# Local attention: probabilities turned by products with diagonals of reciprocal sums

**Profile.** How to read it: one execution, slowest core, us unless ns; L and a number is a source line. 1 busy time by engine, 2 the same in 40 slices (tenths; PEclk the granted TensorE clock), 3 DMA queues, 4 the chain that set the end, 5 groups by cost and what they waited for, 6 DMA issues and landing times. The chain is left out here.

```text
span 2295.4 us, 39353 instructions
## 1 busy us (share of the span) xinstructions
PE 2074.8 (90%) x12908; PEld 1548.1 (67%) x12908; DVE 1098.9 (48%) x4115; ACT 934.9 (41%) x2964; POOL 624.7 (27%) x560
## 2 busy tenths in 40 slices
PE   7999999686999999799989979879996899599998
PEld 4666577554666645466655568768885577499997
DVE  5776244365777732477754358712121455411111
ACT  3554132133677621277752134422221566233332
POOL 0677265422222200122210002313223022212222
PEclk9999899878999999999999979989998899699999
DMA  8600499864930020100000091111221801376662
GB/s 280 240 26 20 136 339 339 225 226 150 341 114 11 11 63 0 39 11 11 11 10 1 0 325 44 40 39 32 31 37 28 276 29 37 117 218 180 181 181 52
DMA packets 161358, 255.35 MB, mean 111 GB/s; under 512 B 37484, under 2 KB 123919, under 8 KB 160246
## 3 DMA queue, kind: packets, MB, share of 16 engines
q1 hardware_dynamic: 131734, 224.62, 28.4%
q0 software_dynamic: 29424, 28.21, 7.0%
HBM read 165.95 MB, written 101.04 MB: 116 GB/s over the span
## 5 line engine op out<-in xcount | busy, mean ns | idle before, releaser
L2720 ACT ACTIVATE m3e_ht<-m3e_h_bank,m3w_b 128x128 f32<-128x128 f32 x312 | 89.2, 368 | 189.8 <-PE m3e_h_bank L2692 189.8
L3325 ACT ACTIVATE la_probs<-la_probs,la_nb,la_invnorm 128x256 f32<-128x256 f32 x256 | 150.2, 594 | 0.2 <-DVE la_nb L3241 0.2
L2703 PE MATMUL m3e_y_bank<-m3w_w,m3e_ht 128*128 x624 | 141.0, 379 | 0.0
L917 POOL DMA_INDIRECT m_xbuf<-m0w_rows,m0w_slots x128 | 127.8, 998 | 41.3 <-issue 35.4
L2874 ACT ACTIVATE m2e_ht<-m2e_h_bank,m2w_b 128x270 f32<-128x270 f32 x128 | 62.3, 487 | 179.8 <-PE m2e_h_bank L2839 179.8
L2495 POOL DMA_INDIRECT m_sum<-m0e_y,m0e_dest x64 | 98.8, 1544 | 99.2 <-DVE m0e_y L2604 71.6
L2667 POOL DMA_INDIRECT out<-m3e_y,m3e_dest x39 | 60.3, 1547 | 240.0 <-DVE m3e_y L2755 238.0
L2703 PEld LDWEIGHTS m3e_y_bank<-m3w_w,m3e_ht 128*128 128x128 f32 x624 | 115.7, 190 | 14.1
L2814 POOL DMA_INDIRECT m_sum<-m2e_y,m2e_dest x48 | 70.2, 1463 | 200.5 <-DVE m2e_y L2922 195.0
L2732 DVE COPY m3e_xt<-m3e_turned_bank 128x256 f32<-128x256 f32 x39 | 16.6, 424 | 221.2 <-PE m3e_turned_bank L2680 221.2
L2839 PE MATMUL m2e_h_bank<-m2e_xt,m2w_w 128*128 128x270 f32 x512 | 122.4, 397 | 0.0
(11 more groups left out here) (502 smaller groups left out, 4818.0 us busy)
## 6 DMA issues: line engine op xcount, KB each, us to landing
m3w_w<-in_m_w SPq DMA_DIRECT2D x32, 1024.0 KB, 6.9
m0w_wgu<-in_m_gu SPq DMA_DIRECT2D x32, 768.0 KB, 10.3
m_xbuf<-all_zeros SPq DMA_DIRECT2D x38, 528.0 KB, 6.2
m2w_w<-in_m_w SPq DMA_DIRECT2D x16, 1024.0 KB, 12.5
m3e_w<-in_m_w SPq DMA_DIRECT2D x15, 1024.0 KB, 6.1
m0e_wd<-in_m_down SPq DMA_DIRECT2D x32, 384.0 KB, 11.0
m_xbuf<-all_zeros SPq DMA_DIRECT2D x16, 576.0 KB, 7.8
m0w_xb<-m_xbuf SPq DMA_DIRECT2D x32, 288.0 KB, 8.0
```

The costliest lines, as they stand in the source:

```text
L917: nc.gpsimd.indirect_dma_start(k.slot_buffers[m.name][0][:, :], bass.IndirectOffsetOnAxis(ahead.slots[:, t, i:i + 1], 0), ahead.rows[t % R ...
L2703: last = nc.tensor.matmul(y_ps[t % 2][0:R, 0:D], h_t[t % 2][:, c, :], ahead.w2[:, bass.ts(e, 1), c, :].rearrange("p o f -> p (o f)"), star ...
L2720: last = nc.scalar.activation(h_t[t % 2][:, 4 * half + i, :], h_ps[t % 2][half][:, i * R:(i + 1) * R], m.act, bias=ahead.b1[:, bass.ds(e * ...
L3325: last = nc.scalar.activation(probs[u][:, hh, :], probs[u][:, hh, :], ACT.Exp, bias=nb[u][:, hh:hh + 1], scale=inv_norm[u][:, hh:hh + 1], ...
```

**Starting point.**

| | before |
|---|---|
| median of 3 runs | 2297.58 us |
| the profiled execution, its span | 2297.21 us, 2295.4 us |
| PE / PEld busy over the span | 2074.8 / 1548.1 us (90% / 67%) |
| DVE, ACT, POOL busy over the span | 1098.9, 934.9, 624.7 us |
| the two local-attention blocks, roughly | 573 to 770 us and 960 to 1190 us |
| one step, from one output product (673.06) to the next (687.29) | 14.23 us |

**Computes.**

```
sim = jnp.einsum('bhwid,bhwjd->bhwij', bq, bk)      # 128 queries x 256 keys a window
sim = jnp.where(mask, -jnp.finfo(sim.dtype).max, sim)
attn = jax.nn.softmax(sim, axis=-1)
out = jnp.einsum('bhwij,bhwjd->bhwid', attn, bv)
...
x = x + o @ wo
```

**Change tried.** The transposes of the probabilities become products: the 64x128 block of probabilities is multiplied by a 64x64 diagonal matrix that holds the reciprocal sums of its queries, so that turning and normalising are one operation. GpSimd makes the diagonals (an identity times the reciprocals) in halves of four heads, in place of the spread copies. The turning of the spread reciprocals, VectorE's scaling of the outputs and one of the two output tiles are gone; ScalarE's copy writes the tile that the output product reads. VectorE takes the reciprocals in two halves. TensorE's turning, its product with the values and its scores are split into halves of four heads, with another order in the step.

```diff
-        spread = s.sb("spread", [P, LH, LD])
-        o, o_t = s.sb("o", [P, 4, P]), s.sb("ot", [P, 4, P])
+        eye, diag = s.sb("eye", [P, LD]), s.sb("diag", [P, LH, LD])
+        o_t = s.sb("ot", [P, 4, P])
...
-        mixed, inverted, spreading, inv_turned = s.steps("mixed"), s.steps("inverted"), s.steps("spreading"), s.steps("invturned")
-        o_copied, o_scaled, made, added = s.steps("ocopied"), s.steps("oscaled"), s.steps("made"), s.steps("added")
+        mixed, inverted, spreading = s.steps("mixed"), s.steps("inverted", *"13"), s.steps("spreading", *"13")
+        o_copied, made, added = s.steps("ocopied"), s.steps("made"), s.steps("added")
...
-                def spread_inv(t):
-                    pool.wait_ge(inverted.sem, inverted.at(t, "inverted"))
-                    pool.wait_ge(inv_turned.sem, inv_turned.at(t - 1, "invturned"))
-                    nc.gpsimd.tensor_copy(spread[:, :, :], inv[t % 2][:, :].unsqueeze(2).broadcast_to([P, LH, LD])).then_inc(spreading.sem, 1)
+                def spread_inv(t, j):
+                    h0 = 2 * (j - 1)
+                    pool.wait_ge(inverted.sem, inverted.at(t, f"{j}"))
+                    pool.wait_ge(p_turned.sem, p_turned.at(t - 1, f"{j}"))
+                    nc.gpsimd.tensor_tensor(diag[:, h0:h0 + 4, :], eye[:, :].unsqueeze(1).broadcast_to([P, 4, LD]),
+                                            inv[t % 2][:, h0:h0 + 4].unsqueeze(2).broadcast_to([P, 4, LD]), ALU.mult).then_inc(spreading.sem, 1)
+
+                def spread_low(t):
+                    spread_inv(t, 1)
+
+                def spread_high(t):
+                    spread_inv(t, 3)
 
                 def power_forward(t):
                     if t >= T - 2:
                         forward.power(pool, t - (T - 2))
 
-                every_step(T, (2, spread_inv), (0, power), (0, power_forward))
+                every_step(T, (2, spread_low), (2, spread_high), (0, power), (0, power_forward))
...
+                for q0 in (0, QH):
+                    nc.vector.tensor_copy(eye[q0:q0 + QH, :], k.ident[q0:q0 + QH, q0:q0 + QH]).then_inc(ready, 1)
...
-                def invert(t):
-                    dve.wait_ge(exped.sem, exped.at(t, "3"))
-                    dve.wait_ge(spreading.sem, spreading.at(t - 2, "spreading"))
-                    nc.vector.reciprocal(inv[t % 2][:, :], total[t % 2][:, :]).then_inc(inverted.sem, 1)
-
-                def scale_o(t):
-                    dve.wait_ge(o_copied.sem, o_copied.at(t, "ocopied"))
-                    dve.wait_ge(inv_turned.sem, inv_turned.at(t, "invturned"))
-                    dve.wait_ge(made.sem, made.at(t - 1, "made"))
-                    nc.vector.tensor_tensor(o_t[:, :, :], o[:, :, :], v_ps[:, :].rearrange("p (c n) -> p c n", c=4),
-                                            ALU.mult).then_inc(o_scaled.sem, 1)
+                def invert(t, j):
+                    h0 = 2 * (j - 1)
+                    dve.wait_ge(exped.sem, exped.at(t, f"{j}"))
+                    dve.wait_ge(spreading.sem, spreading.at(t - 2, f"{j}"))
+                    nc.vector.reciprocal(inv[t % 2][:, h0:h0 + 4], total[t % 2][:, h0:h0 + 4]).then_inc(inverted.sem, 1)
+
+                def invert_low(t):
+                    invert(t, 1)
+
+                def invert_high(t):
+                    invert(t, 3)
...
-                every_step(T, (2, maxima), (3, scale_o), (0, rope_q), (3, add), (0, norm_next), (0, norms), (2, invert), (0, rope_k), (0, forward_stats), steps=T)
+                every_step(T, (2, maxima), (2, invert_low), (0, rope_q), (3, add), (0, norm_next), (2, invert_high), (0, norms), (0, rope_k),
+                           (0, forward_stats), steps=T)
...
                 def copy_o(t):
                     act.wait_ge(mixed.sem, mixed.at(t, "mixed"))
-                    act.wait_ge(o_scaled.sem, o_scaled.at(t - 1, "oscaled"))
-                    nc.scalar.copy(o[:, :, :], c_ps[:, :].rearrange("p (c n) -> p c n", c=4)).then_inc(o_copied.sem, 1)
+                    act.wait_ge(made.sem, made.at(t - 1, "made"))
+                    nc.scalar.copy(o_t[:, :, :], c_ps[:, :].rearrange("p (c n) -> p c n", c=4)).then_inc(o_copied.sem, 1)
...
-                def score(t):
+                def score(t, half=None):
                     u = t % 2
                     if t < LAST:
-                        pe.wait_ge(p_copied.sem, p_copied.at(t - 1, "3"))
+                        pe.wait_ge(p_copied.sem, p_copied.at(t - 1, "1" if half == 0 else "3"))
                     else:
                         pe.wait_ge(p_copied.sem, p_copied.at(t - 2, "3"))
                         pe.wait_ge(maxed.sem, maxed.at(t - 1, "max3"))
                     pe.wait_ge(qk_copied.sem, qk_copied.at(t, "k"))
-                    for j0 in (0, 2):
+                    for j0 in ((0, 2) if half is None else (half,)):
                         for i in range(2):
                             for w, kt in enumerate((k_t[1 - u], k_t[u])):
                                 for j in (j0, j0 + 1):
...
                                     if i == 1 and w == 1:
                                         last.then_inc(scored.sem, 1)
 
-                def turn_p(t):
+                def score_low(t):
+                    score(t, 0)
+
+                def score_high(t):
+                    score(t, 2)
+
+                def turn_p(t, banks=(0, 2)):
                     if t == LAST - 1:
                         pe.wait_ge(maxed.sem, maxed.at(LAST, "max3"))
                     if t == LAST:
                         pe.wait_ge(p_copied.sem, p_copied.at(LAST - 1, "3"))
-                    for j0 in (0, 2):
+                    for j0 in banks:
                         pe.wait_ge(exped.sem, exped.at(t, f"{j0 + 1}"))
+                        pe.wait_ge(spreading.sem, spreading.at(t, f"{j0 + 1}"))
                         for i in range(4):
                             for w in range(2):
                                 for half in range(2):
                                     q0, c0 = QH * half, (2 * i + w) * QH
-                                    last = nc.tensor.transpose(score_ps[j0 + half][:, c0:c0 + QH], probs[t % 2][q0:q0 + QH, 2 * j0 + i, w * P:(w + 1) * P],
-                                                               k.ident[q0:q0 + QH, q0:q0 + QH])
+                                    last = nc.tensor.matmul(score_ps[j0 + half][:, c0:c0 + QH], probs[t % 2][q0:q0 + QH, 2 * j0 + i, w * P:(w + 1) * P],
+                                                            diag[q0:q0 + QH, 2 * j0 + i, :], start=True, stop=True, skip_group_check=True)
                                     if i == 3 and w == 1:
                                         last.then_inc(p_turned.sem, 1)
 
-                def mix(t):
-                    u = t % 2
+                def turn_low(t):
+                    turn_p(t, (0,))
+
+                def turn_high(t):
+                    turn_p(t, (2,))
+
+                def mix(t, chunks=range(4)):
                     pe.wait_ge(v_copied.sem, v_copied.at(t, "vcopied"))
                     pe.wait_ge(copied.sem, copied.at(min(t + 2, T - 1), "copied"))
                     pe.wait_ge(o_copied.sem, o_copied.at(t - 1, "ocopied"))
-                    for c in range(4):
+                    for c in chunks:
                         if c % 2 == 0:
                             pe.wait_ge(p_copied.sem, p_copied.at(t, f"{c + 1}" if t < LAST else "3"))
                         for w in range(2):
...
                                 p0 = LD * (hh % 2)
                                 last = nc.tensor.matmul(c_ps[p0:p0 + LD, c * P:(c + 1) * P], v[(t - 1 + w) % 4][:, hh * LD:(hh + 1) * LD],
                                                         probs_t[:, hh, w, :], start=w == 0, stop=w == 1, skip_group_check=True)
-                    last.then_inc(mixed.sem, 1)
-
-                def turn_inv(t):
-                    pe.wait_ge(spreading.sem, spreading.at(t, "spreading"))
+                    if 3 in chunks:
+                        last.then_inc(mixed.sem, 1)
+
+                def mix_low(t):
+                    mix(t, (0, 1))
+
+                def mix_high(t):
+                    mix(t, (2, 3))
+
+                def output(t):
+                    pe.wait_ge(o_copied.sem, o_copied.at(t, "ocopied"))
                     pe.wait_ge(added.sem, added.at(t - 1, "added"))
                     pe.wait_ge(v_copied.sem, v_copied.at(min(t + 2, T - 1), "vcopied"))
                     for c in range(4):
-                        last = nc.tensor.transpose(v_ps[:, c * P:(c + 1) * P], spread[:, 2 * c:2 * c + 2, :].rearrange("p h e -> p (h e)"), k.ident[:, :])
-                    last.then_inc(inv_turned.sem, 1)
-
-                def output(t):
-                    pe.wait_ge(o_scaled.sem, o_scaled.at(t, "oscaled"))
-                    for c in range(4):
```

(35 more changed lines are left out.)

**Outcome.** Run time went up by 3.5%.

The kernel after takes 2376.46 us (median of 10 runs, 2364.99 to 2384.11), beside 2297.95 us for the kernel before in the same session: a ratio of 1.0346, 95% interval 1.032 to 1.0372. It is slower by 78.5 us. The profiled execution has a span of 2374.4 us.

A forecast was written before the change was run, and what follows sets the result against it. TensorE's instruction time was taken to bound the 32 local-attention steps: 2.4 us for turning plus 0.2 for shape changes less 0.6 saved gives 2.0 us a step, 64 us in all, so 2362 us, range 2318 to 2388.

The forecast's parts named there:

- TensorE is the limit: Local-attention steps: TensorE busy 14.17 of 14.23 us at clock 1.00, VectorE and ScalarE with 3 to 4 us slack.
- Twice the instructions: Turning of probabilities: 32 transposes of one instruction each become float32 products of two each, 64 a step.
- The pace of the loads: Turning products: weight loads, not the 64 moving columns, set about 0.055 us an instruction; about 3.6 us, 2.4 more.
- The changes of shape: TensorE's step: the split into halves adds some changes of tile shape, estimated at 0.2 us.
- The saving: TensorE's step: 0.6 us less, from the reciprocals' turning (0.50) and the wait for VectorE's scaling (about 0.1).
- No new wait for the diagonals: Ahead of the turning: GpSimd's diagonals and VectorE's reciprocals are ready before TensorE needs them; no new wait expected.
- The two ways out: Alternatives for the turning products' price: as cheap as transposes, near 2285 us, or pace halved, about 2320 us.
- The way to a faster kernel: Turning products cost no more than transposes, one instruction each: near 2285 us; faster by over 1% had chance 0.03.
- The way to about 2320 us: Turning products: 64 moving columns halve the pace, so they cost 2.3 us; about 2320 us, no separate chance given.

**Why the prediction held.**

**The main cause.** A product with a diagonal costs TensorE far more than the transpose that it replaces, and TensorE is what limits the step. The 32 transposes of a step took 1.14 us; the products are 64 instructions and take 3.86 us, 2.72 us more, in 32 steps 87 us. With the transposes put back alone, and everything else of the change left in (the outputs stay unnormalised), the kernel took 2288.39 us, a ratio of 0.9996 to the kernel before, where the change has 1.0346; the two local-attention blocks took 502.6 us together, 502.8 before and 588.3 with the change. The prediction was 2362 us with a range of 2318 to 2388; measured were 2376.46 us. The mechanism was right; three of its sizes and one statement on waits were not.

**TensorE is the limit.** The prediction said so from 14.17 us busy in a step of 14.23. It held: the step grew by 2.75 us, and the parts of TensorE's own timeline account for all of it, although VectorE's work fell by 0.65 us.

**Twice the instructions.** The prediction read from the score products, 16 of them in 32 instructions, that a float32 product becomes two instructions and a transpose one. The profile of the kernel after has 2048 instructions where there were 1024.

**The pace of the loads.** It said that narrow moving data would not help, since the weight loads set the pace, and took 0.055 us an instruction, 3.6 us for the 64. Inside a group that held: 32 products take 2.00 us from the first start to the last end, and with the last one's 0.27 us off, 31 distances of 0.056. What it left out is the passage from one group to the next: start to start a group takes 1.93 us, 0.060 an instruction, so the 64 take 3.86. The two causes of the pace were tried apart, in runs whose attention output is zero: with 32 moving columns in place of 64 a group of 32 instructions still took 1.91 us (1.93 without the cut); with 64 weight columns in place of 128 it took 1.07 us, and the kernel 2318.3 us (1 run). That second run also changes the tile shape from 64x128 to 64x64, which was not taken apart. The weight rows of the profile show the other half of the price: a load for a transpose goes faster than the same load for a product. First the kernel before, transposes, then the kernel after:

```profile
676.70 1.07 PEld L3437 LDWEIGHTS la_score_bank<-all_ident,la_probs 64*128 64x128 f32 x32 [0.76 <-ACT la_probs L3325]
```

```profile
691.35 1.86 PEld L3455 LDWEIGHTS la_score_bank<-la_diag,la_probs 64*128 64x128 f32 x32 [0.76 <-ACT la_probs L3336]
```

Both are 32 loads of 64x128, 1.07 us against 1.86. So the count doubled, and start to start an instruction takes 0.060 us where it took 0.036: 2 times 1.7 is the factor of 3.4. The Trainium skill, "TensorE: Matmul & The Clock Gate", section "LDWEIGHTS (loading the stationary operand)", says that the time of a load goes by the columns of the weights and not by the contraction; the run with half the weight columns agrees on the columns, with 135 ns for one load in place of 188, and no run here changed the contraction.

**The changes of shape.** The prediction estimated them at 0.2 us a step. The values and scores in halves cost 0.35 us and the turning in two groups 0.14: with TensorE's old order put back the step fell from 16.98 to 16.49 us, the two blocks by 9.7 us, though the timed ratio (1.0329) stayed within the noise of the change's own. From the first group of the product with the values to the last of the scores the tile shape changes three times where it changed once. In the Trainium skill, "TensorEngine Tiling (Array Packing)", section "Key Properties", it is said that such a change drains the engine. The trace fits that: the first weight load of the turning, behind a projection of another shape, starts only with its own product (both at 691.35), while that of the output product, behind a projection of the same shape, starts 0.43 us ahead of it (704.36 and 704.79). The idle 0.76 us of the weight loads in the rows above is not a price of the change: it stands in the kernel before too.

**The saving.** This was mis-sized as much as the turning: 0.6 us a step was booked for the dropped turning of the reciprocals (0.50) and the wait for VectorE's scaling (0.1). Measured were 0.32 (0.22 ahead of the output product, 0.10 in it), and none of it from the turning. The prediction counted TensorE's instruction time and left out what that instruction time was hiding: the q projection overwrites the bank from which ScalarE copies the turned q. The turning of the reciprocals had lain between them; without it TensorE waits. With the output product moved into that place the wait vanished, and in the trace the step was 0.56 us shorter and the two blocks 13.8 us; the timed ratio, 1.0315 with an interval of 1.0297 to 1.0332, just overlaps that of the change.

**No new wait for the diagonals.** It held in the repeated steps: the diagonals of a half are done before TensorE turns it. It failed at the ends of the blocks, where VectorE takes the last reciprocals behind the last maxima. First the kernel before, there waiting for VectorE's maxima, then the kernel after:

```profile
787.44 2.63 PE L3421 MATMUL la_score_bank<-la_kt,la_qt 64*128 64x128 f32 x32 [1.99 <-DVE la_mx L3236]
```

```profile
827.98 5.97 PE L3455 MATMUL la_score_bank<-la_diag,la_probs 64*128 64x64 f32 x64 [1.87 <-POOL la_diag L3157]
```

The new wait of 1.87 us is not what the change costs. The kernel before had waits of its own there, and with the transposes put back alone the wait for the diagonals stayed (1.88 us) in a block of 250.6 us. Behind the wait TensorE worked at a low granted clock, by the windows view of the kernel after:

```profile
810.21:827.98 17.77, 15.08 (x181) 12.27 (x181) 12.75 (x55) 10.99 (x31) 4.83 (x5) 1.00 0.03 10
827.98:834.93 6.95, 6.95 (x68) 6.50 (x69) 3.26 (x7) 3.35 (x12) 0.48 (x1) 0.59 0.07 19
834.93:844.62 9.69, 9.69 (x105) 8.80 (x104) 3.12 (x11) 3.08 (x7) 2.21 (x4) 0.76 0.01 2
```

The 64 products with diagonals of the last step but one took 5.90 us there (827.98 to 833.88), in place of 3.72 to 3.86 at full clock. The tail of the first block, from its last full step to the feed-forward, grew from 34.7 to 43.5 us, by 8.8; the three turnings in it alone grew from 3.4 to 13.9 us, and shorter waits and the dropped turnings of the reciprocals give a part back.

**From the forecast to the measured time.** The 13 repeated steps of the first block grew from 187.8 to 220.7 us, by 33.0, its tail by 8.8 and its start by 0.7; together that is the block's 42.4 us. The prediction's 2.0 us times 32 steps gave 64 us; 78.5 is 2.45 a step. A repeated step has 0.75 us more than forecast: the turning (2.72 for 2.4, with the second group's 0.14 in it), the values and scores in halves (0.35 for 0.2) and the saving that did not come (0.32 for 0.6). Against that stand one-off waits in the first and last steps of the kernel before, 2.8 us a block (187.8 less 13 times 14.23), which the longer steps hide. So part of the closeness of 2362 to 2376 us is luck: the forecast had neither these waits nor the low clock at the ends of the blocks.

**The two ways out.** The way to a faster kernel needed a product to cost what a transpose did, one instruction at 0.036 us; it is excluded by 64 instructions at 0.060. The way to about 2320 us needed the narrower moving data to halve the price of an instruction; it is excluded by the cut to 32 columns that saved 0.02 us a group. Its number does not come out of its condition either: 64 instructions at half of 0.055 us are 1.8 us and not 2.3, which would give about 2305 us.

**What to carry to other kernels.**

Before a transpose on TensorE is turned into a product so that it also scales, count both: in float32 the transposes here were one instruction at 0.036 us and the products two at 0.060, and what they absorbed (one turning of 0.50 us and work of an engine with slack) was worth 0.32 us a step, less than the 0.49 that the halves cost. What set the price of these small products was the weights that they load, so moving 32 columns in place of 64 gained nothing. When an instruction is dropped from the limiting engine, look for the wait that it covered, and put other work of that engine in its place.

**What was not expected of the hardware.**

- The same 64x128 float32 weights load faster for a transpose than for a product: 32 loads in 1.07 against 1.86 us, 139 against 188 ns for one.
- At 32 or 64 moving columns a product with 64x128 weights costs the same (1.91 and 1.93 us for 32 instructions).
- A stall of 1.87 us near the end of a block was followed by a granted clock of 0.59 over the next 6.95 us, although TensorE was busy all that time; 0.59 is near the lower of the clock's two levels (1.2 of 2.4 GHz), and the product with the values behind it (834.93 to 838.54) ran at 0.50 and took 3.61 us in place of 1.90. What triggers it stays open: the same stall in the run with the output product first was followed by 64 products in 3.72 us, at a clock of 1.00, and the low clock came one group later; in the second block of the kernel after, too, the 64 products behind a stall of 1.88 us took 3.79 us. The low clock is not new with the change: in the kernel before, the stall of 1.99 us was followed by granted clocks of 0.75 and 0.64 over the next 5.5 us.
